# Six local-attention layers on one core: row-half score units, variance from turned tokens, a norm chain in single steps, and new orders on every engine

### Which function is being tuned?

```python
xn = layernorm(x)                       # x: 8 x 512 x 128, float32
# out = x + global_attention(xn) + layers(xn)
for i in range(6):                      # the layers; 16 heads of 64, windows of 32
    x = attn_layer(shift_tokens(x), Wqkv[i], q_scale[i], k_scale[i], Wo[i]) + x
    x = ffn_layer(shift_tokens(x), ln_g[i], ln_b[i], W1[i], b1[i], W2[i], b2[i]) + x

def attn_layer(x, Wqkv, qs, ksc, Wo):
    q, k, v = split(x @ Wqkv)
    q = l2norm(q) * qs;  k = l2norm(k) * ksc
    q, k = rotate(q), rotate(k)         # cos, sin and a scale that depends on the token
    # each window of 32 queries sees its own and the previous window: 64 keys
    sim  = einsum('bhwie,bhwje->bhwij', q, k2) * 8, masked
    attn = softmax(sim)
    return (attn @ v2) @ Wo

def ffn_layer(x, g, bln, W1, b1, W2, b2):
    mu = x.mean(-1); var = ((x - mu) ** 2).mean(-1)
    xn = (x - mu) / sqrt(var + 1e-05) * g + bln
    a, gate = split(xn @ W1 + b1)
    return a * gelu(gate) @ W2 + b2
```

### Which lines change?

Scores: before, the contraction ran over all 128 partitions against a block-diagonal key tile (half of it zeros), 64 queries-by-keys products of two heads in one matmul with 128 moving columns. Now each matmul contracts 64 partitions (one head) with 64 moving columns; the two row halves write to different PSUM banks, and a unit is written in two parts (`p` = 0 and 1) that other work can stand between. Queries are copied by 8 DMAs a unit instead of 4. The layout of the scores, masks and maxima changes from (t, h) to (h, t), and heads are permuted by `BESIDE`.

Variance: the centring matmul, the squares on ACT and the eight one-column matmuls go; the shifted tokens are transposed, and VectorE takes `bn_stats` and `bn_aggr` from PSUM. The norm chain has ten links, each a call of its own in VectorE's order with other work between, and two separate instructions ahead of it. Tokens are transposed once per item instead of twice; the late copy is made by two DMAs. Weights are loaded in smaller pieces. Every `body` has a new order, with stages of an item spread from `x_3` to `x_7`.

```diff
-            def scores(n, g):
-                k = slot(("scores", n, g), s_masked, s_masked.at(n, g + 1))
-                pe.wait_ge(qp_loaded.sem, qp_loaded.at(n, 16 * 4 * (g + 1)))
...
-                for t in range(T):
-                    for p in range(2):
-                        for c in range(4):
-                            w, at = 4 * t + c, 256 * (t % 2) + 128 * p
-                            last = pe.matmul(pair_ps[32 * c:32 * c + 32, k, t // 2, at:at + 128], qp[:, g, p, WIN * w:WIN * w + WIN],
-                                             kbd[:, g % 2, p, :, WIN * w:WIN * w + SPAN], start=True, stop=True, skip_group_check=True)
-                last.then_inc(s_ready.sem, 1)
+            def scores(n, g, p):
+                if p == 0:
+                    slot(("scores", n, g), s_masked, s_masked.at(n, g + 1))
+                    pe.wait_ge(qp_loaded.sem, qp_loaded.at(n, 16 * 8 * (g + 1)))
...
+                for t in range(T):
+                    for c in range(4):
+                        for z in range(2):
+                            w, at, rows = 4 * t + c, SPAN * (T * p + t), slice(64 * z, 64 * z + 64)
+                            last = pe.matmul(pair_ps[32 * c:32 * c + 32, k, z, at:at + SPAN], qp[rows, g, p, WIN * w:WIN * w + WIN],
+                                             kp[rows, g % 2, p, WIN * w:WIN * w + SPAN], start=True, stop=True, skip_group_check=True)
+                if p:
+                    last.then_inc(s_ready.sem, 1)
...
             def token_transposes(n):
-                k = slot(("xt", n), xt_done, xt_done.at(n, 1))
-                for late in range(2):
-                    for t in range(T):
-                        at = t * P + WIN * late
-                        last = pe.transpose(pair_ps[:, k, late, t * P:(t + 1) * P], xs[:, n % 2, at:at + P], ident[:])
+                pe.wait_ge(xs_ready.sem, xs_ready.at(n, 2))
+                k = slot(("xt", n), xt_copied, xt_copied.at(n, 1))
+                for t in range(T):
+                    last = pe.transpose(pair_ps[:, k, 0, t * P:(t + 1) * P], xs[:, n % 2, WIN + t * P:WIN + (t + 1) * P], ident[:])
                 last.then_inc(xtr_ready.sem, 1)
...
-            def variance(n):
...
-                for t in range(T):
-                    last = pe.matmul(sq_sums[:, P + t:P + t + 1], csq[:, t * P:(t + 1) * P], mean, start=True, stop=True, skip_group_check=True)
-                last.then_inc(var_ready.sem, 1)
...
-            def centred(n):
+            def turn_ffn_tokens(n):
                 pe.wait_ge(xf_done.sem, xf_done.at(n, 2))
-                k = slot(("xc", n), csq_done, csq_done.at(n, 1))
-                pe.matmul(pair_ps[:, k, 0, :], centre[:], xf[:], start=True, stop=True).then_inc(xc_ready.sem, 1)
+                k = slot(("turned", n), halves_done, halves_done.at(n, 1))
+                for t in range(T):
+                    last = pe.transpose(pair_ps[:, k, 0, t * P:(t + 1) * P], xf[:, t * P:(t + 1) * P], ident[:])
+                last.then_inc(xt_turned.sem, 1)
...
+            def token_halves(n):
...
+                for t in range(T):
+                    last = dve.bn_stats(halves[:, t, :], pair_ps[:, k, 0, t * P:(t + 1) * P])
+                last.then_inc(halves_done.sem, 1)
+
+            def token_moments(n):
...
+                for t in range(T):
+                    last = dve.bn_aggr(moments[:, t, :], halves[:, t, :])
+                last.then_inc(moments_done.sem, 1)
+
+            def variances(n):
...
+                dve.tensor_scalar(sq_sums[:, NSUM:NRN], moments[:, :, 1], EPS, None, ALU.add).then_inc(var_done.sem, 1)
+
+            def least_sums(k):
...
+                dve.tensor_scalar(sq_sums[:, 0:NSUM], sq_sums[:, 0:NSUM], TINY, None, ALU.max).then_inc(sums_least.sem, 1)
+
+            def norm_step(k, i):
...
+                if i > 1:
+                    dve.wait_ge(steps.sem, steps.at(k, i - 1))
+                if i == 1:
+                    dve.scalar_tensor_tensor(y.bitcast(I32), x.bitcast(I32), -0.5, magic.to_broadcast([P, hi - lo]), ALU.mult, ALU.add).then_inc(steps.sem, 1)
+                elif i % 3 == 2:
+                    dve.tensor_tensor(t, y, x, ALU.mult).then_inc(steps.sem, 1)
...
             def queries(n, g):
...
                 for p in range(2):
-                    for half in range(2):
-                        sp.dma_start(qp[64 * half:64 * half + 64, g, p], qr[64 * p:64 * p + 64, half]).then_inc(qp_loaded.sem, 16)
+                    for z in range(2):
+                        for half in range(2):
+                            src, dst = 64 * p + 32 * z, 64 * z + 32 * half
+                            sp.dma_start(qp[dst:dst + 32, g, p], qr[src:src + 32, half]).then_inc(qp_loaded.sem, 16)
...
+            def shift_tokens(n):
...
+                sp.dma_start(xt[WIN:P, 0], xt[0:P - WIN, 1]).then_inc(xt_shifted.sem, 16)
+                sp.dma_start(xt[0:WIN, 0, 1:T], xt[P - WIN:P, 1, 0:T - 1]).then_inc(xt_shifted.sem, 16)
```

The orders are changed in the same way on every engine; a piece of TensorE's:

```diff
-                if x_5 is not None: up(x_5, 2)
...
-                if x_2 is not None: scores(x_2, 2); scores(x_2, 3)
-                if x_1 is not None: square_sums(x_1, 3)
-                if x_5 is not None: down(x_5)
...
+                if x_5 is not None: scores(x_5, 2, 0)
+                if x_7 is not None: turn_ffn_tokens(x_7)
+                if x_5 is not None: scores(x_5, 2, 1)
+                if x_6 is not None: combine(x_6, 0, 1)
+                if x_4 is not None: square_sums(x_4, 3)
+                if x_6 is not None: combine(x_6, 2)
```

More of the change, by code:

```diff
@@ L791, in layers_part @@
         xf = sb("xf", [P, N])
-        csq = sb("csq", [P, N])
+        halves = sb("halves", [P, T, 6])
+        moments = sb("moments", [P, T, 2])
         xn = sb("xn", [P, N])
@@ L800, in layers_part @@
         pair_ps = ps("pair_ps", [P, 2, 2, N])
-        early, consts, xs_set, kbd_set = (sem(x) for x in ("early", "consts", "xs_set", "kbd_set"))
+        early, consts, xs_set, kp_set = (sem(x) for x in ("early", "consts", "xs_set", "kp_set"))
         wqk_loaded = [tally(f"wqk_loaded_{g}", 16) for g in range(UNITS)]
-        mvo_loaded = tally("mvo_loaded", 16)
-        up_loaded = tally("up_loaded", 32)
+        mvo_loaded = [tally(f"mvo_loaded_{q}", 16) for q in range(4)]
+        w1c_loaded, w2_loaded = tally("w1c_loaded", 16), tally("w2_loaded", 16)
         xs_ready = tally("xs_ready", 2)
@@ L820, in layers_part @@
         keys_done = tally("keys_done", UNITS)
-        kbd_loaded = [tally(f"kbd_loaded_{k}", 16 * 8 * UNITS // 2) for k in range(2)]
+        kp_loaded = [tally(f"kp_loaded_{k}", 16 * 8 * UNITS // 2) for k in range(2)]
         s_ready = tally("s_ready", UNITS)
@@ L861, in bodies @@
         def bodies(body):
-            for i in range(-1, ITEMS + 6):
-                body(i, known(i + 1), *(known(i - k) for k in range(7)))
+            for i in range(-1, ITEMS + 7):
+                body(i, known(i + 1), *(known(i - k) for k in range(8)))
         @block.sync
@@ L883, in _ @@
                 load_wqk(0, g)
[L884 to L888, removed]
+            sp.dma_start(mask[:], d["mask"]).then_inc(consts, 16)
+            for q in range(4):
+                load_mvo(0, q)
+            load_w1c(0)
+            load_w2(0)
+            sp.wait_ge(kp_set, 2)
             def queries(n, g):
@@ L931, in store, with body @@
                 sp.dma_start(d["out"][b].rearrange("(t p) c -> p t c", p=P), sums(b).rearrange("p (t c) -> p t c", c=C)).then_inc(res_stored, 16)
[L933 to L940, removed]
+            def body(i, x_ahead, x_0, x_1, x_2, x_3, x_4, x_5, x_6, x_7):
+                if x_4 is not None: queries(x_4, 3); keys(x_4, 0); next_wqk(x_4, 3); keys(x_4, 1)
+                if x_5 is not None: shift_tokens(x_5)
+                if x_3 is not None: queries(x_3, 0)
+                if x_6 is not None: next_mvo(x_6, 1)
+                if x_3 is not None: queries(x_3, 1)
+                if x_6 is not None: next_mvo(x_6, 0)
+                if x_4 is not None: keys(x_4, 2); keys(x_4, 3)
+                if x_7 is not None: next_w1c(x_7)
+                if x_3 is not None: next_wqk(x_3, 2); next_wqk(x_3, 0)
+                if x_6 is not None: next_mvo(x_6, 3); next_mvo(x_6, 2)
+                if x_3 is not None: queries(x_3, 2); next_wqk(x_3, 1)
+                if x_7 is not None: next_w2(x_7)
             bodies(body)
@@ L1073, in up, with up_value, down @@
                     if n % B == 0:
-                        pe.wait_ge(up_loaded.sem, up_loaded.at(n // B, 32))
+                        pe.wait_ge(w1c_loaded.sem, w1c_loaded.at(n // B, 16))
                 k = slot(("up", n, c), hid_done, hid_done.at(n, c + 1))
[L1076 to L1086, removed]
+                at = P * (NC_ + c)
+                pe.matmul(pair_ps[:, k, 1, :], w1c[:, at:at + P], xn[:], start=True, stop=True).then_inc(h_ready.sem, 1)
+            def up_value(n, c):
+                at = P * c
```

(112 more changed lines are left out.)

341 lines of the change are left out of this document (140 added, 201 removed).

### What does the profiler show before the change?

How to read it: one execution, slowest core, us unless ns; L and a number is a source line. 1 busy time by engine, 2 the same in 40 slices (tenths; PEclk the granted TensorE clock), 3 DMA queues, 4 the chain that set the end, 5 groups by cost and what they waited for, 6 DMA issues and landing times.

```text
span 3463.4 us, 71935 instructions
## 1 busy us (share of the span) xinstructions
PE 3295.0 (95%) x27964; PEld 1634.9 (47%) x27964; DVE 2841.0 (82%) x3289; ACT 1825.1 (53%) x2684; POOL 2637.8 (76%) x1918
## 2 busy tenths in 40 slices
PE   6899976899999999999999999999999999999987
PEld 4333333454545454555545454555555454555443
DVE  6899937888888888888888888888888888888863
ACT  2578843455454555555454555555454555555442
POOL 3223228988888888888888888888888888888860
PEclk7899988999999999999999999999999999999999
DMA  6333133333333333333323333323333233333331
GB/s 211 81 61 64 37 103 78 74 74 74 81 73 83 77 72 72 85 81 75 80 68 77 76 85 78 72 70 86 81 73 79 71 77 76 86 75 74 74 75 30
DMA packets 178111, 270.05 MB, mean 78 GB/s; under 512 B 42480, under 2 KB 67056, under 8 KB 176112
## 3 DMA queue, kind: packets, MB, share of 16 engines
q1 hardware_dynamic: 174032, 251.03, 30.0%
q10 hardware_dynamic: 3744, 14.43, 1.2%
HBM read 44.43 MB, written 19.55 MB: 18 GB/s over the span
## 4 chain that ended last, share of the span: by engine, by line
PE 65%; DVE 5%; POOL 5%; SPq 4%; ACT 4%; issue 1%; DMA 1%; POOLq 0%; DVEq 0%; ACTq 0%
PE ly_to_ps L1061 19%; PE ly_pj_ps L980 14%; PE ly_pair_ps L1029 8%; PE ly_pair_ps L1049 7%; SPq L906 4%; PE ly_pair_ps L1078 4%; PE ly_to_ps L1085 4%; DVE ly_prod L1165 3%; ACT ly_u L1339 3%; PE ly_pair_ps L1018 2%; PE ly_nq_ps L990 2%; DMA ly_kbd<-ly_kr 1%; PE ly_pair_ps L1038 1%; POOL ly_kr L1412 1%; POOL ly_kr L1411 1%
## 5 line engine op out<-in xcount | busy, mean ns | idle before, releaser
L1165 DVE SCALAR_TENSOR_TENSOR ly_prod<-ly_pj_ps,ly_few,ly_tables 128x1024 f32<-128x1024 f32 x768 | 964.6, 1272 | 189.7 <-ACT ly_sq L1308 171.6
L1308 ACT ACTIVATE ly_sq<-ly_pj_ps 128x512 f32<-128x512 f32 x768 | 451.1, 602 | 745.6 <-PE ly_pj_ps L980 701.9
L980 PE MATMUL ly_pj_ps<-ly_xs,ly_wqk 128*128 128x512 f32 x1536 | 795.1, 615 | 34.2 <-DVE ly_prod L1165 21.8
L1061 PE MATMUL ly_to_ps<-ly_u,ly_mvo 128*128 128x512 f32 x1536 | 720.6, 598 | 0.2 <-DVE x_all L1238 0.2
L1417 POOL TENSOR_TENSOR ly_sq<-ly_sq 128x512 f32<-128x512 f32 x384 | 490.7, 1278 | 229.1 <-ACT ly_sq L1308 228.7
L1339 ACT COPY ly_u<-ly_pair_ps 128x1024 f32<-128x1024 f32 x384 | 378.7, 1013 | 239.0 <-PE ly_pair_ps L1049 239.0
L1421 POOL TENSOR_TENSOR ly_sx<-ly_sx,ly_smax 128x1024 f32<-128x1024 f32 x192 | 365.4, 1903 | 145.1 <-DVE ly_smax L1205 145.1
L980 PEld LDWEIGHTS ly_pj_ps<-ly_xs,ly_wqk 128*128 128x128 f32 x1536 | 268.8, 191 | 426.2 <-issue 291.5
L1061 PEld LDWEIGHTS ly_to_ps<-ly_u,ly_mvo 128*128 128x128 f32 x1536 | 277.1, 190 | 287.2 <-issue 287.2
L1049 PE MATMUL ly_pair_ps<-ly_pt,ly_xt 32*128 32x512 f32 x3072 | 383.9, 613 | 20.0 <-ACT ly_u L1339 13.0
L1029 PE MATMUL ly_pair_ps<-ly_kbd,ly_qp 128*32 128x128 f32 x12288 | 376.0, 276 | 24.2 <-DMA ly_kbd<-ly_kr 21.0
(11 more groups left out here) (122 smaller groups left out, 4351.8 us busy)
## 6 DMA issues: line engine op xcount, KB each, us to landing
ly_qp<-ly_qr SPq DMA_DIRECT2D x768, 128.0 KB, 2.3
ly_kbd<-ly_kr SPq DMA_DIRECT2D x1536, 64.0 KB, 2.0
ga_parts_dram<-ga_parts SPq DMA_DIRECT2D x16, 384.0 KB, 2.5
ga_qs<-ga_parts_dram SPq DMA_DIRECT2D x96, 64.0 KB
ga_ks<-ga_parts_dram SPq DMA_DIRECT2D x96, 64.0 KB
ly_wqk<-in_wqk SPq DMA_DIRECT2D x24, 256.0 KB, 3.4
ly_mvo<-mvo_dram SPq DMA_DIRECT2D x6, 1024.0 KB, 6.5
mvo_dram<-ga_pt ACTq DMA_DIRECT2D x4, 1024.0 KB, 6.1
```

Source lines behind the costliest of these rows:

```text
L980: pe.matmul(pj_ps[:, j % 2, :], wqk[:, g, j % TILES, :], xs[:, n % 2, WIN:], start=True, stop=True).then_inc(proj_ready.sem, 1)
L1061: last = pe.matmul(to_ps[:], mvo[:, h, :], u[:, :, :, h, :].rearrange("p t c q -> p (t c) q"), start=(h == 0), stop=(h == LH - 1))
L1165: dve.scalar_tensor_tensor(prod[:, k], pj_ps[:, j % 2, :].unsqueeze(1).to_broadcast([P, 2, N]), gains[:, n // B, k:k + 1], tables[:, table ...
L1308: act.activation(sq[:, k, :], pj_ps[:, j % 2, :], ACT.Square).then_inc(sq_done.sem, 1)
```

### How long did it take before?

| what | value |
|---|---|
| time, median of 3 (lowest to highest) | 3470.89 us (3467.76 to 3474.08) |
| the profiled execution, its span | 3463.4 us |
| PE busy | 3295.0 us (95%) |
| PEld busy (weight loads, beside PE) | 1634.9 us (47%) |
| DVE busy | 2841.0 us (82%) |
| POOL busy | 2637.8 us (76%) |
| ACT busy | 1825.1 us (53%) |
| chain that ended last | PE 65%, DVE 5%, POOL 5%, SPq 4%, ACT 4% |

### Faster or slower?

New time over old: 0.9762, so faster.

| kernel | time, median (lowest to highest) | ratio to before, 95% interval |
|---|---|---|
| before | 3470.8 us (3467.76 to 3474.08) | 1 |
| after | 3390.76 us (3384.84 to 3392.63) | 0.9762 (0.9749 to 0.9776) |

The kernel became 80 us faster by the medians, each of four runs; the ratio makes it 2.4%, or 83 us. The forecast was 134 us.

What follows compares the result with a forecast made beforehand. TensorE was taken to bound the layers: 59.7 us an item, less 1.8 and 2.1, plus 1.5 of waits, made 57 us, 134 us less over 48 items: 3,335 us, range 3,275 to 3,415.

Steps and rivals of the forecast that it cites:

- The variance work, 1.8 us an item: On TensorE, the centring matmul and the one-column matmuls go, 0.9 us an item each, 1.8 together.
- Transposes that come and go, nil: On TensorE, four of eight token transposes go and four of the feed-forward tokens come: no net change.
- Scores, 7.1 to 5 us an item: TensorE's score matmuls: 512 instructions at 9 to 10 ns replace 256 at 28 ns, saving 2.1 us an item.
- the time that columns alone would need: Score matmuls: 1.8 us an item if columns alone were the limit, which issue and weight loads would not allow.
- Waits, 1.5 us: Three engines near 53 to 55 us cannot all be tight: 1.5 us of waits added, making 57 us an item.
- the 295 ns of a norm link: VectorE: each of eight small new statistics instructions costs at most as much as a norm link, 295 ns.
- the 53 us an item of the forecast: VectorE's busy time rises from 51 to 53 us an item through eight small statistics instructions.
- GpSimd stayed at 52 us, as forecast: GpSimd's busy time stays at 52 us an item.
- the 41 us of the forecast: SyncE: 66 DMAs make some 41 us, which fits but makes queries later.
- the ends of the pipeline: The ends of the pipeline, like the global attention, were taken to stay as they were.
- the forecast's own sum, 55.4 us an item: What TensorE needs per item after the variance and score savings, before 1.5 us of waits is added.
- The named time of 3,390 us for row halves that do not overlap: Scores stay at 7.1 us an item, only the 1.8 us gain remains, and the kernel takes near 3,390 us.

### Why the forecast had the right sign and was too large

**What bounds the kernel.** The forecast took TensorE's order as the item's time, since TensorE was 99% busy at full clock. This holds after the change: 1132.87 of 1140 us busy at full clock, and with a centring-like matmul and four one-column matmuls put back into the new orders the kernel took 3464.8 us, ratio 0.9987 to before. That is the main cause of the outcome: an item became 1.87 us shorter, 57.98 after 59.85, and the centring matmul (0.93) and the one-column matmuls (0.81) that went are 1.74 us of TensorE's order. Putting like work back cost 2.25% of before, 78 us, of the 2.38% gained.

**The variance work, 1.8 us an item.** The size was right to 0.1 us. What the forecast did not see is that it can't be had alone: in the old orders the new variance made the kernel slower, 3517.1 us, as the weighted sum of tokens then waited 1.6 us an item for a PSUM slot that VectorE freed late. One group earlier it was 3513.5 us, with a wait of 1.5 us in another place. The new orders are thus needed to keep what the variance gives. By themselves they are no gain: putting back the scores cost 55 us and putting back the work of the variance 78, and both together would stand near 3,520 us, above the kernel before. This is an estimate from the two runs; both together were not run. Which part of the new orders keeps the waits away (the single steps of the norm chain, the smaller weight loads, the places in the orders) was not tested.

**Transposes that come and go, nil.** Four went for 0.38 us and four came for 0.59, 0.2 us more. They stand between two parts of a score unit; with the parts joined they held 0.50.

**Scores, 7.1 to 5 us an item.** This term was mis-sized, the largest miss of the forecast: 7.26 became 6.56, a saving of 0.70 instead of 2.1. An instruction took 12.8 ns where the estimate had 9 to 10. Row halves do run side by side: with the scores of before in the new orders a half unit took 1.01 us against 0.79, and the kernel 3438.4 us. By this comparison the row halves save 1.53 us an item, three quarters of the 2.1; the split into parts and the changed neighbours took 0.83 back. For a part has fixed costs that the columns don't show: after 32 instructions at 7 ns there is a gap, then each source matmul takes 17 ns with 64 columns and with 32 alike, and at the end 146 ns pass before the next wide matmul starts. Halving the columns took only 12% off the scores. The forecast also named 1.8 us as the time that columns alone would need. That does not follow from its own row: 110 ns for 128 columns make 3.5 us for 512 instructions of 64 over eight tiles, and the best stretch of the trace, 56 ns for eight, makes 3.6. No other term used it. The Trainium skill ("TensorE: Matmul & The Clock Gate", Part 3, Measured speedup vs the span model) has about 4 ns for each further tile; the kernel after shows 7 ns in its fast stretch and 8.5 in a long run, and only with 32 columns did eight instructions start in 32 ns. The Trainium skill ("TensorE: Matmul & The Clock Gate", Part 3, The mechanism) names a 64-deep reorder window; the fast stretch here is 32 weight loads and 32 matmuls, which agrees in number, but no run here varied it.

**No term for splitting and mixing.** The forecast left the other groups as they were. Combine, up and down hold 0.79 us more per item, project 0.22 less. The 0.79 are nine more changes of tile shape: a wide matmul step of 429 ns is 523 ahead of a group on a part of the array and 533 behind it. The parts of a unit next to each other again, nothing else changed, took 3347.2 us, 36 us less than the kernel after. So the split, one of the named changes, costs about 1% of the kernel's time.

**Waits, 1.5 us.** The forecast took the busy time alone, which left out some 0.5 us of idle time, and added 1.5, as three engines near full could not all be tight. This step was wrong in sign: time in which TensorE ran nothing fell from 0.50 to 0.21 us an item. The gaps of GpSimd at 90% and VectorE at 88% hardly reach TensorE. Before, it waited for ScalarE, VectorE and DMAs between 1200 and 3200 us (6.3, 5.9 and 3.3 us); after, for nothing that the profile names:

```profile
PE ly_pair_ps L1049 <- issue: 5.6, 12, 0.8
...
PE ly_to_ps L1081 <- issue: 0.7, 1, 0.7
```

With the scores of before in the new orders idle time was 0.01 us an item.

**VectorE.** Statistics of 283 ns and aggregations of 155 ns, four of each, stayed below the 295 ns of a norm link that was the bound. But VectorE did not rise from 51 to the 53 us an item of the forecast: it was busy for 2841.0 us in both executions. What made up for the statistics was not taken apart. GpSimd stayed at 52 us, as forecast. **SyncE**: 16 key copies take 10 us as before; 16 query copies, two units, span 14.6 us, waits for the queries included. How much of SyncE's time this is without the waits, to set beside the 41 us of the forecast, was not measured. It ends in time, as no wait of TensorE between 1200 and 3200 us is for a DMA:

```profile
2004.93 10.01 SPq L914 DMA_DIRECT2D ly_kp<-ly_kr  x16
...
2016.67 14.59 SPq L904 DMA_DIRECT2D ly_qp<-ly_qr  x16
```

The wrong terms partly cancelled. The scores saved 1.4 us less than forecast, and 0.86 us of dearer neighbours and transposes were not counted; idle time fell by 0.3 us where the forecast had it rise by 1.0. That leaves 0.9 us an item, 2.8 forecast and 1.87 measured. With the ends of the pipeline, which gained less, it makes 80 us and not 134. That the time came so near is in part luck: without the added waits, which never came, the forecast's own sum, 55.4 us an item, would have given some 3,265 us. The named time of 3,390 us for row halves that do not overlap came out nearly to the microsecond, but not by its mechanism.

### What carries over to other kernels?

Price small matmuls by the distance between their starts, and look at a whole group with its last step, not at their columns: here a long run settled at 67 ns for eight tiles, with 64 columns and with 32. Count the changes of tile shape: each change to a part of the array and back cost about 0.1 us on the wide matmul ahead, 0.11 to 0.13 on the last small one and 0.1 on the first wide one behind. When one engine is full, sum its order from start to start, before and after; that sum gave 57.98 us for a kernel whose busy shares said only "full". Work taken off the full engine and given to another needs the buffers between them to come free in time, so it and the order must be changed together.

### What was not expected of the hardware?

- Float32 score matmuls on eight tiles of 64 x 32 start mostly 7 ns apart for the first 32 instructions. Then the weight loads pause, and the pace is 17 ns for each pair that a source matmul makes, whether it streams 64 or 32 columns.
- The first matmul on the whole array behind the scores starts 146 ns after the last score matmul, against 7 to 17 ns inside the group, and 0.1 us is still visible behind it: two wide instructions are 1.13 us long instead of 1.02. The last wide one ahead of a change takes 0.1 us more too. Full-array transposes between wide matmuls cost no such thing (432 ns against 429).
- Matmuls of one column with weights of 128 x 128 took 101 ns each, start to start.
